# Six gate projections of an LM tower: full-array float32 products against 64x64 quadrant products in pairs

### What is the reference?

```python
q = x @ Wq + bq
k = (x @ Wk + bk) * inv_sqrt_d
v = x @ Wv + bv
gates = x @ Wg + bg
i_pre, f_pre, o_pre = jnp.split(gates, 3, axis=-1)
log_i = softcap(i_pre + input_bias)
log_f = -jax.nn.softplus(f_pre)
```

```python
m_next = jnp.maximum(lf + m, li)
i_s = jnp.exp(li - m_next)
f_s = jnp.exp(lf + m - m_next)
M = f_s[:, :, None] * M + i_s[:, :, None] * (vt[:, :, None] * kt[:, None, :])
n = f_s * n + i_s * kt
h_raw = jnp.einsum('bij,bj->bi', M, qt)
denom = jnp.maximum(jnp.abs(jnp.einsum('bi,bi->b', n, qt))[:, None], 1e-06)
h = jax.nn.sigmoid(op) * (h_raw / denom)
```

### What does the change do?

The six projections become three twins: g7 with g8 (input and forget gate), g9 with g6 (output gate and keys), g5 with g15 (queries and values). A twin takes two banks. Its first projection is made of two 64x64 products from `xT`, rows 0 to 63 into partitions 0 to 63 and rows 64 to 127 into partitions 64 to 127. Its second is made of two from `xS`, a copy of `xT` with its halves swapped, which use the two other quadrants of the array: rows 0 to 63 into partitions 64 to 127, and the other way round. Ahead of each twin goes one 128x128 bf16 product of the identity with the mask into the first bank, which the quadrants then overwrite. `xS` is written by two transfers from `xT`, started by SP at the new step g20; it shares its memory with `uT`. `latest` takes over the body of `behind`, and `both` gives the waits for a twin's two banks. The four lists of the order of steps are all new.

```diff
@@ -86,7 +86,7 @@
         gcum = sb("gcum", [P, T])
         wexp = sb("wexp", [P, T])
         eexp = sb("eexp", [P, T])
-        uT = sb("uT", [P, T])
+        uT = xS = sb("uT", [P, T])
         ek = sb("ek", [P, T])
         wdec = sb("wdec", [P, T])
         nst = ek
@@ -171,20 +171,20 @@
 
 
 
-        ORDER = ("x0 b38 x1 a32 m0 b39 b5 m1 a33 x2 f0 b40 c0 a34 m2 m3 c1 m4 c2 m5 d1 m6 x3 d2 m18 b41 g1 x4 x5 "
-            "g2 m19 d3 c3 g3 g4 a35 g7 c4 x6 c5 b6 b7 m7 b8 b9 m8 d4 b10 m11 b11 m9 d5 a36 b12 m10 c6 b13 a37 "
-            "b42 g8 c7 x7 d6 b14 m12 b15 a38 m13 b16 g9 b17 d7 b18 g5 g18 b19 c8 b20 d8 d9 b21 c9 g17 e0 m14 "
-            "g6 m15 b43 b22 c10 g10 d10 g19 c11 e1 e2 g11 d11 c22 b23 g12 e7 c23 q0 e8 e11 b24 m16 b25 m17 "
-            "b26 g13 b27 g14 g15 q1 q2 q3 g16 e12 b28 q4 e3 b29 b30 h0 b31 e4").split()
-
-        READ_ACT = ("b38 m0 m1 b39 b5 c0 b40 b41 g1 a34 c1 c2 c3 g4 c4 g7 a36 c5 m7 m8 m11 m10 c6 m12 g8 c7 g9 g5 c8 "
-            "g18 c9 m15 b22 e0 c10 g17 g10 g19 e1 e7 c22 b23 b24 q0 b25 g12 b26 b27 g14 b28 b29 e3 b30 b31 h0").split()
-
-        READ_DVE = ("x0 x1 a32 a33 x2 g1 c0 m2 g2 c1 m3 m4 m5 c2 x3 x4 x5 m6 m18 c3 m19 a35 c4 x6 a37 b6 b8 b9 b10 "
-            "b11 c5 m9 b12 m12 c6 m13 b13 x7 b14 b16 b17 m14 b18 c7 b19 c8 b20 b21 m15 b43 c9 m16 c10 c11 g6 "
-            "e2 m17 e8 g11 e11 c23 e12 g13 g15 e4 g16 q1 q2 q3").split()
-
-        READ_POOL = ("b38 b39 b40 b41 g2 g3 m5 f0 b42 a37 m13 m14 a38 m16 m17 g15 g16 q2 q4").split()
+        ORDER = ("m0 x0 b38 b39 x1 m1 a32 b5 m2 c0 g1 g2 m3 a33 c1 m4 c2 a34 x2 d1 b40 m5 x3 m6 x4 d2 m18 x5 m19 "
+            "b41 d3 f0 x6 c3 a35 m7 c4 b6 b7 b8 d4 b9 c5 b10 m8 d5 b11 m11 b12 m9 b13 g3 b42 c6 m10 b14 b15 "
+            "b16 c7 b17 g4 b18 e0 b19 g20 d6 e1 b20 x7 d7 b21 c8 g7 b43 m12 g8 d8 c9 g9 g6 m13 g18 b22 a36 d9 "
+            "c10 d10 e2 c11 a37 g17 g10 q0 d11 c22 g19 e7 b23 g11 g12 q1 b24 g13 m14 g14 g5 e8 b25 c23 b26 q2 "
+            "m15 b27 m16 e11 q3 b28 b29 q4 b30 g15 g16 b31 e12 e3 a38 h0 e4 m17").split()
+
+        READ_ACT = ("b38 m0 b39 m1 b5 b40 c0 b41 c1 c2 a34 c3 m7 a36 c4 m8 g1 m11 c5 c6 m10 m12 g4 c7 e0 c8 g7 g8 m15 "
+            "c9 g9 b22 g18 c10 g17 g10 e1 g19 q0 e7 c22 b23 b24 g12 b25 g14 g5 b26 b27 b28 b29 b30 b31 e3 h0").split()
+
+        READ_DVE = ("x0 x1 m2 a32 m3 c0 a33 c1 m4 g1 m5 x2 c2 x3 m6 x4 m18 m19 x5 x6 c3 a35 a37 b6 b8 c4 b9 c5 b10 "
+            "b11 g2 b12 m9 m12 b13 c6 b14 m13 b16 b17 b18 b19 m14 b20 c7 b21 x7 c8 m15 b43 m16 c9 c10 m17 g6 "
+            "e2 c11 g11 e8 g13 q1 e11 c23 g15 e12 g16 e4 q2 q3").split()
+
+        READ_POOL = ("b38 b39 b40 b41 m5 a37 b42 a38 g2 g3 m13 m14 m16 f0 m17 g15 g16 q2 q4").split()
 
 
         MAXIMA = [(f"b{6 + 8 * b + 2 * t + x}", b, t, h, m) for b in range(2) for t in range(NT) for x in range(2)
@@ -202,7 +202,7 @@
                     b22=[("mrow", 1)], a32=[("yn", 1)], a33=[("yn", 2)], a34=[("ynT", 1)], a35=[("x2", 1), ("hx", 1)],
                     e0=[("xf", 1)], e2=[("lg", 1)], e3=[("wT", 1)], c23=[("ot", 1)],
                     **{f"x{e}": [("xg", e + 1)] for e in range(NE)})
-        TWIN = dict(m2="m3", m4="m5")
+        TWIN = dict(m2="m3", m4="m5", g7="g8", g9="g6", g5="g15")
         TENANTS = [x for step in ORDER if step in READ and step not in TWIN.values()
                    for x in (step, TWIN.get(step)) if x]
         NTH = {step: 1 + [t for t in TENANTS if t[0] == step[0]].index(step) for step in TENANTS}
@@ -220,9 +220,9 @@
 
         BANK, used = {}, {bank: bank for bank in range(8)}
         for step in TENANTS:
-            at = ORDER.index({"m3": "m2", "m5": "m4"}.get(step, step))
+            at = ORDER.index({b: a for a, b in TWIN.items()}.get(step, step))
             free = [bank for bank in range(8) if not taken(bank, at)]
-            BANK[step] = min(free, key=used.get)
+            BANK[step] = min([b for b in free if b != BANK.get({b: a for a, b in TWIN.items()}.get(step))], key=used.get)
             used[BANK[step]] = 100 + at
 
 
@@ -247,7 +247,7 @@
         PER = dict(
             idxc=1, x0=16 * G, xm=1, xres=1, g_sum=1, g_nm=1, xc=1, xsq=1, g_var=1, g_v=1, g_bits=1, g_half=1,
             g_guess=1, g_newton=12, xn=1,
-            xT=1, qT=1, kT=1, gx=2, gabs=1, gexp=1, gln=1, lf=1, lso=1, si=1, so=1, li=1, mscan=1, lfc=1,
+            xT=1, xS=32, qT=1, kT=1, gx=2, gabs=1, gexp=1, gln=1, lf=1, lso=1, si=1, so=1, li=1, mscan=1, lfc=1,
             gcum=1, aw=1, ae=1, wexp=1, eexp=1, uT=1, ek=1, wdec=1, nst=1, wqx=1, prod=1, hw=1,
             ktok=1, utok=1, atm=2, dlt=2, dltw=1, state=NC - 2, stT=2, hgT=1, ht=1, dabs=1, den=1, rd=1, hsq=1,
             hsum=1, rd2=1,
@@ -307,8 +307,16 @@
 
         def behind(step, several, it, stages):
 
+            return latest([(step, bank) for bank in several], it, stages)
+
+        def both(step, twin, it, stages):
+
+            return latest([(step, BANK[step]), (twin, BANK[twin])], it, stages)
+
+        def latest(users, it, stages):
+
             last = {}
-            for bank in several:
+            for step, bank in users:
                 mine = [u for u in USERS[bank] if u[0][0] in stages]
                 at = [u[0] for u in mine].index(step)
                 back = 0
@@ -387,6 +395,12 @@
                 for step in [x for x in ORDER if x[0] in stages]:
                     n = it - SKEW[step[0]]
                     misc = banks[BANK[step]] if step in BANK else None
+                    if step == "g20":
+                        if later(n):
+                            sp.wait_ge(s["utok"], upto("utok", n - 1))
+                        sp.wait_ge(s["xT"], upto("xT", n))
+                        for b in range(2):
+                            sp.dma_start(xS[D * b:D * b + D, :], xT[D - D * b:P - D * b, :]).then_inc(s["xS"], 16)
                     if step == "b41":
 
 
@@ -474,7 +488,7 @@
                     n = it - SKEW[step[0]]
                     misc = banks[BANK[step]] if step in BANK else None
                     c, k = step[0], int(step[1:])
-                    if step in BANK and step not in TWIN.values():
+                    if step in BANK and step not in TWIN.values() and step not in ("g5", "g7", "g9"):
                         for name, value in before(step, BANK[step], it, stages):
                             pe.wait_ge(s[name], value)
                     if step in TWIN:
@@ -482,11 +496,18 @@
                     if step == "g4":
                         pe.wait_ge(s["xn"], upto("xn", n))
                         four(step, lambda t: xn[:, 2 * t:2 * t + 2, :].rearrange("p b d -> p (b d)"))
-                    if c == "g" and 5 <= k <= 9:
-                        pe.wait_ge(s["xT"], upto("xT", n))
-                        done(step, mm(misc[:, :], proj[:, (0, 1, 3, 4, 5)[k - 5], :], xT[:, :]))
-                    if step == "g15":
-                        done(step, mm(misc[:, :], proj[:, 2, :], xT[:, :]))
+                    if step in ("g5", "g7", "g9"):
+                        pe.wait_ge(s["xS"], full("xS", n))
+                        for name, value in both(step, TWIN[step], it, stages):
+                            pe.wait_ge(s[name], value)
+                        mm(misc[:, 0:P], identb[:, :], maskb[:, 0:P])
+                        for src, bank, j, way in ((xT, pair[0], (0, 1, 3, 4, 5)[k - 5], 1),
+                                                  (xS, pair[1], {5: 2, 7: 4, 9: 1}[k], -1)):
+                            for b in range(2):
+                                at = D * b if way == 1 else D - D * b
+                                last = mm(bank[at:at + D, :], proj[D * b:D * b + D, j, D * b:D * b + D],
+                                          src[D * b:D * b + D, :])
+                            done(step, last)
                     if step == "m0":
                         pe.wait_ge(s["kT"], upto("kT", n))
                         four(step, lambda t: kT[:, t * P:(t + 1) * P])
```

### What does the profiler show before the change?

How to read it: one execution, slowest core, us unless ns; L and a number is a source line. 1 busy time by engine, 2 the same in 40 slices (tenths; PEclk the granted TensorE clock), 3 DMA queues, 4 the chain that set the end, 5 groups by cost and what they waited for, 6 DMA issues and landing times.

```text
span 1519.6 us, 25935 instructions
## 1 busy us (share of the span) xinstructions
PE 1326.9 (87%) x8210; PEld 599.5 (39%) x8272; DVE 1118.3 (74%) x2348; ACT 766.6 (50%) x1191; POOL 669.0 (44%) x1245
## 2 busy tenths in 40 slices
PE   0464777999999999999999999999999999999978
PEld 0233343434444444434343444444443534433322
DVE  2326668788887878788888878788888888857444
ACT  0323546465564737374655646383746565353432
POOL 4457374627364454535272644446353524320000
PEclk9855889999999999999999999999999999999989
DMA  4002030203020110302020201102020202020000
GB/s 123 7 8 50 6 54 2 55 9 55 3 57 6 33 28 8 54 8 54 8 54 1 57 4 43 17 14 48 8 54 8 48 9 47 3 54 9 1 8 7
DMA packets 39908, 42.58 MB, mean 28 GB/s; under 512 B 23040, under 2 KB 33664, under 8 KB 38272
## 3 DMA queue, kind: packets, MB, share of 16 engines
q1 hardware_dynamic: 35760, 37.71, 10.7%
q0 software_dynamic: 4096, 4.20, 3.4%
HBM read 27.87 MB, written 14.02 MB: 28 GB/s over the span
## 4 chain that ended last, share of the span: by engine, by line
PE 60%; DVE 19%; issue 9%; ACT 7%; POOL 3%; DMA 1%; SPq 1%; ACTq 0%; DVEq 0%; POOLq 0%
PE psum L429 55%; PE psum L435 3%; DVE hh L1171 3%; DVE nm L1046 2%; ACT sl L831 2%; ACT pr L795 1%; DVE mext L922 1%; DVE gcum L930 1%; DVE ls L1113 1%; DVE mn L911 1%; DVE xg L1164 1%; DVE mn L934 1%; PE psum L523 1%; DVE kT L905 1%; ACT wexp L727 1%
## 5 line engine op out<-in xcount | busy, mean ns | idle before, releaser
L831 ACT ACTIVATE sl<-psum 128x1024 f32<-128x1024 f32 x192 | 196.5, 1023 | 270.8 <-PE psum L429 260.2
L1171 DVE TENSOR_TENSOR hh<-psum,sl 128x1024 f32<-128x1024 f32 x192 | 234.9, 1224 | 118.4 <-PE psum L429 56.1
L1046 DVE TENSOR_REDUCE nm<-psum 128x1 f32<-128x384 f32 (+3 forms) x352 | 210.9, 638 | 57.2 <-PE psum L429 56.5
L429 PE MATMUL psum<-xh,w 64*128 64x512 f32 x768 | 217.4, 639 | 19.4 <-ACT utok L738 8.4
L429 PE MATMUL psum<-xg,w 64*64 64x512 f32 (+1 forms) x1024 | 207.9, 616 | 8.1 <-DVE hh L1171 7.6
L429 PE MATMUL psum<-hh,w 128*64 128x512 f32 x768 | 197.5, 607 | 1.1 <-DVE hh L1171 1.1
L795 ACT ACTIVATE pr<-psum 128x512 f32<-128x512 f32 (+1 forms) x352 | 171.9, 564 | 39.0 <-PE psum L429 38.3
L429 PE MATMUL psum<-maskb,identb 128*128 128x128 bf16 (+2 forms) x704 | 172.8, 246 | 15.8 <-issue 7.0
L1212 POOL DMA_INDIRECT x<-in_table,idxc x128 | 122.4, 956 | 40.9 <-issue 38.4
L357 POOL TENSOR_TENSOR mt<-mt 128x8 f32<-128x8 f32 (+1 forms) x96 | 19.9, 207 | 248.6 <-DVE mt L346 243.6
L429 PE MATMUL psum<-ks,qs 128*128 128x128 bf16 (+3 forms) x482 | 108.7, 299 | 15.7 <-DVE nm L1046 11.8
(11 more groups left out here) (224 smaller groups left out, 2318.0 us busy)
## 6 DMA issues: line engine op xcount, KB each, us to landing
qs<-qscr SPq DMA_DIRECT2D x32, 256.0 KB
qscr<-qp SPq DMA_DIRECT2D x16, 384.0 KB, 2.5
qs<-qscr SPq DMA_DIRECT2D x32, 128.0 KB
out<-ot SPq DMA_DIRECT2D x32, 128.0 KB, 2.0
kscr<-kp SPq DMA_DIRECT2D x16, 192.0 KB, 2.7
ks<-kscr SPq DMA_DIRECT2D x16, 192.0 KB
x<-in_table,idxc POOLq DMA_INDIRECT x128
ks<-kscr SPq DMA_DIRECT2D x16, 128.0 KB
```

Of the source, the lines that this page charges most:

```text
L429: return pe.matmul(out, lhsT, rhs, start=start, stop=stop, **k)
L831: act.activation(sl[:, u % 2, :, :], h1pair, ACT.Silu).then_inc(s["silu"], 1)
L1046: dve.tensor_reduce(out=nm[:, t, b * NH + h:b * NH + h + m], in_=sring[u % 2][:, 0:m * w].rearrange("p (h w) -> p h w", w=w), axis=AX, op= ...
L1171: tt(out=hh[:, k % 2, :, :], in0=h3pair, in1=sl[:, k % 2, :, :], op=ALU.mult).then_inc(s["hh"], 1)
```

### What were the times without the change?

| | |
|---|---|
| time before, median of 3 runs | 1527.16 us (1523.28 to 1528.53) |
| profiled execution, its own time | 1521.45 us |
| its span in the trace | 1519.6 us |
| TensorE busy (matmul) | 1326.9 us, 87% |
| VectorE busy | 1118.3 us, 74% |
| ScalarE busy | 766.6 us, 50% |
| GpSimd busy | 669.0 us, 44% |
| the six projections, 192 records | 115.5 us of TensorE |
| chain of waits that ended last, by engine | PE 60%, DVE 19%, issue 9%, ACT 7%, POOL 3% |

### What did the forecast say?

The prediction took TensorE to bound the steady stretch. Quadrants save 32 to 43 us; less a few us for the copy at the start and some for new waits, net about 32 us less: 1495 us, range 1475 to 1523.

### Faster or slower?

The edit cost 2.4% of the run time.

The changed kernel took 1561.84 us (median of 4 runs, 1557.93 to 1563.24) beside 1525.22 us for the kernel before on the same chip: 1.0237 times as long, 95% interval 1.0204 to 1.0269. The profiled execution has a span of 1556.1 us, 36.5 us more than before. The forecast was 1495 us.

A forecast was written before the change was run, and what follows sets the result against it.

The forecast's parts named there:

- a shorter TensorE stream shortens the period: In the steady stretch: TensorE, busy 382.6 of 400 us, is the limit, as long as VectorE, at 83%, does not take over.
- the quadrants' saving: Six projections as three quadrant groups: 2.0 to 2.7 us less for each of 16 pairs, 32 to 43 us.
- the swapped copy: Two 128 KB transfers before the first quadrant product: hidden in the steady stretch, a few us more in the first iterations.
- some us: Deduction, not sized further, for new waits, as each group needs two free banks at once and the order is new.
- The case that it named for the other side: Copy or second bank late: TensorE waits some 3.5 us in each of sixteen iterations, 56 us, giving 1545 us; slower 0.12.

### Why was the prediction wrong?

The main cause of the 2.4% is one PSUM bank. The third product of queries and keys, the one with `wk`, was given the bank that the values' projection, the second half of a twin (two projections made together), had filled before it. The rule that gives out banks takes the one that was filled longest ago; the two banks of that twin, values in bank 2 and queries in bank 6, tied, and the lower number won. VectorE empties that bank late, behind a chain of scans and of small operations of the router, so TensorE stood idle for 2.05 us in each steady iteration and ran at half clock for 3.4 us in every second one. With that product in the bank of the queries' projection, which ScalarE empties early, and nothing else changed, the kernel took 1523.65 us, 1.0009 times the kernel before, in place of 1561.84 us and 1.0237 times.

Point by point:

- The forecast held that a shorter TensorE stream shortens the period, since TensorE was busy 383 of 400 us. It does so only where TensorE is not made to wait. With the new order and full-array products the period was 84.61 us; with quadrants it was 84.64, as TensorE arrived about 2 us earlier at a bank that came free no earlier; with quadrants and the other bank it was 82.52.
- It put the quadrants' saving at 2.0 to 2.7 us for each pair of sequences. In the steady period that was right: 84.61 less 82.52 is 2.09 us, and a twin took 1.18 us with its mask product against 1.98 as two full-array products. It counted that for all 16 pairs, 32 to 43 us. The whole run gave about 24 (from 1.0164 to 1.0009 times the kernel before): in the profiled executions 23.7 of 27.2 us lie in eleven iterations of the steady stretch.
- It expected the swapped copy to be hidden in the steady stretch and to add a few us at the start. That was right in kind: TensorE waited for it twice, in the first 100 us, 8.3 us together.
- It took off "some us" for two banks at once and for the new order. This is the step that failed, in both halves. The bank was worth 2.3% (from 1.0237 to 1.0009), about 35 us. The new order with its twins but without a quadrant cost 1.6% (1550.51 us beside 1522.99), about 25 us, which just eats the quadrants' saving even when that bank is not waited for.
- The case that it named for the other side, a second bank or a copy that comes late, 1545 us, was of the right kind. But in the steady stretch no twin waited for its banks or its copy (in the first four iterations they waited for banks, 0.87 to 1.45 us at a time); a later step lacked the bank, because the twin's reader had given it back late. And the wait cost more than its length: 1.3 us more in each iteration that ran partly at half clock.

So the sum is, each kernel against the kernel before on its own chip: 1.6% more for the new order and the twins, 1.6% less for the quadrants, and 2.3% more for the bank, which makes the 2.4%; in us about 25, 24 and 35. With the other bank the steady period is shorter than before, 82.52 us beside 83.19, and eleven iterations take 6.7 us less; filling and emptying the pipeline take 10.9 us more and use that up.

What makes VectorE late can be read in its timeline in the changed kernel:

```profile
771.32 1.74 DVE L956 TENSOR_TENSOR mn<-li,gcum 128x512 f32<-128x512 f32 x1
...
774.08 1.18 DVE L1156 TENSOR_TENSOR lg<-lg,rev 128x64 f32<-128x64 f32 x1
775.29 0.22 DVE L1134 TENSOR_REDUCE ls<-lg 128x8 f32<-128x64 f32 x1
775.55 0.93 DVE L1158 TENSOR_TENSOR lg<-lg,ls 128x64 f32<-128x64 f32 x1
776.52 1.20 DVE L1159 TENSOR_TENSOR lg<-lg 128x64 f32<-128x64 f32 x1
777.75 0.69 DVE L1197 TENSOR_TENSOR ot<-psum,ot 128x512 f32<-128x512 f32 x1
778.36 0.74 DVE L960 SCALAR_TENSOR_TENSOR uT<-psum,bias,eexp 128x512 f32<-128x512 f32 x1
```

The last line empties the bank: `uT` is made of the values' projection. The product that waits starts at 779.15. The lists place six operations of the router (on `lg` and `ls`), one of the queries and the output between the scans and it. The other bank of the twin had been emptied 4.8 us sooner (timeline of ScalarE):

```profile
773.63 0.69 ACT L720 ACTIVATE qT<-psum,bias 128x512 f32<-128x512 f32 x1
```

What the new order itself costs, 1.42 us in the steady period and 14 us in filling and emptying, was not isolated. It is no wait of TensorE that the profile shows. Over six steady iterations (busy time by stretch: TensorE, its weight loads, VectorE, ScalarE, GpSimd; clock; the kernel before, then the new order with full-array products):

```profile
434.07:933.21 499.14, 478.06 (x3081) 217.52 (x3104) 413.81 (x877) 282.86 (x445) 246.58 (x463) 1.00 0.15 28
447.50:955.22 507.72, 494.96 (x3105) 218.42 (x3103) 413.09 (x876) 282.79 (x445) 242.66 (x462) 1.00 0.15 28
```

TensorE is busy 16.9 us more for the same products, and its waits for other engines fall from 16.1 us to 6.8. (The 24 records by which the two differ are missing from the first trace; 2.9 us shown as idle there are probably theirs, so they explain little of the 16.9.) Which steps take TensorE longer in the new order, and why, stays open.

Another loss was seen where the old order was kept and only the projections were moved out of the stretch of the score maxima: three products of 0.97 us left it, and it got only 1.14 us shorter, since TensorE waits for VectorE there (2.1 us in each iteration then). The twins force that move, as only one bank is free in that stretch. With the old order the move cost 50 us as full arrays, and quadrants gave 16 back. The trace speaks against the same loss in the new order: TensorE's waits for VectorE's maxima are 0.2 us in each iteration there.

The Trainium skill, TensorEngine Tiling (Array Packing), under Restrictions and Gotchas, states that row tiling raises the pressure on PSUM, as different row tiles write to different banks. Here that reason does not hold: the two row halves of one projection run side by side and write to the two halves of one bank, and a twin's second bank is for its second projection. On the pressure these runs agree: two banks were held at once, and one product that took over the bank with the late reader cost about 35 us.

### What carries over to other kernels?

When two results are made at once in two banks, look at who empties each, and when; hand on the bank with the early reader first, and give the next product nothing from the late one. A rule that goes by when a bank was filled does not see this. A saving on a busy engine is worth its size only up to the next thing that this engine must wait for, so follow its stream behind the change and ask of each step whether its bank or input is ready that much earlier too. And work that sits among waits for another engine is partly free where it is, here some 1.8 us of 2.9: before moving it, measure how much shorter the stretch that it leaves will get.

### What did the runs show of the hardware?

In the changed kernel a wait of TensorE of 2.04 us was followed at once by half clock: granted 0.50 from 693.1 to 696.5 us, a product of 1.12 us took 2.08, and the iteration 1.3 us longer. Up to 1040 us it came in every second iteration, though each one had the wait. With the product in the other bank and the wait gone the clock stayed at full from 300 to 1350 us.

Small VectorE operations on 128x64 elements took 0.93 to 1.20 us where their usual length is 0.22, while GpSimd ran its products on 128x512 beside them (timeline of GpSimd in the changed kernel):

```profile
773.82 1.36 POOL L1241 TENSOR_TENSOR ek<-eexp,kT 128x512 f32<-128x512 f32 x1 [1.32 <-ACT eexp L750]
775.13 1.26 POOL L1243 TENSOR_TENSOR wqx<-wexp,qT 128x512 f32<-128x512 f32 x1
776.36 1.27 POOL L1245 TENSOR_TENSOR hw<-wexp,ab 128x512 f32<-128x512 f32 x1
```

The reduction among them, with one input, kept its 0.22 us. The Trainium skill, SBUF — State Buffer, under Who interferes with whom, states that a VectorE instruction with two inputs in SBUF contends with a GpSimd instruction that reads SBUF; the trace agrees, with 1.20 us beside 0.22. Once in the steady stretch such an operation took 5.34 us (from 1114.89): it ended when the last of four GpSimd products was over that ran one behind the other from 1115.44 to 1120.15, and TensorE's wait for the bank was then 3.48 us. In the iteration shown, the four long operations in VectorE's timeline above are some 3.7 us over their usual lengths (0.68 and 0.22 us; the first of them lay beside a GpSimd product at 771.44). Without that the bank would have come free sooner; how much of the 2.05 us of waiting this explains was not tried.
